# Cross attention: the order of the values product, the turns and the output copy

## The diff under test

Two program orders change inside the loop over units; no instruction's shape changes. On TensorE values(m-1) comes ahead of turns(m), and the two waits that turns(m) had for the copies of TP are left to values(m-1), which has the same ones. On ScalarE the output copy(m-1) comes ahead of the turned half(m).

```diff
@@ tensor @@
                 for m in range(NU):
                     if m + 2 < NU:
                         scores(m + 2)
+                    if m:
+                        values(m - 1)
                     pe.wait_ge(probs_ready, m + 1)
-                    if m:
-                        pe.wait_ge(turned_act, m)
-                        pe.wait_ge(turned_dve, m)
                     for h in range(2):
                         for k in range(2):
                             for t in range(2):
                                 ins = pe.transpose(TP[:, h, k, t * P:(t + 1) * P], PN[:, m % 2, 2 * h + t, k * P:(k + 1) * P], ident[:, 0:P])
                         ins.then_inc(turned, 1)
-                    if m:
-                        values(m - 1)
                 values(NU - 1)
@@ scalar @@
                 for m in range(NU):
                     if m + 1 < NU:
                         exps(m + 1)
+                    if m:
+                        out_copy(m - 1)
                     act.wait_ge(turned, 2 * m + 1)
                     if m >= 2:
                         act.wait_ge(out_ready, m - 1)
                     act.activation(PT[:, m % 2, 0], TP[:, 0], ACT.Copy).then_inc(turned_act, 1)
-                    if m:
-                        out_copy(m - 1)
                 out_copy(NU - 1)
```

## The program it belongs to

```python
q = (x @ Wq).reshape(B, Nq, HEADS, DIM_HEAD)
k = (context @ Wk).reshape(B, context.shape[1], HEADS, DIM_HEAD)
v = (context @ Wv).reshape(B, context.shape[1], HEADS, DIM_HEAD)
sim = jnp.einsum('bihd,bjhd->bhij', q, k) * SCALE
attn = jax.nn.softmax(sim, axis=-1)
out = jnp.einsum('bhij,bjhd->bihd', attn, v)
out = out.reshape(B, Nq, HEADS * DIM_HEAD)
return out @ Wo + bo
```

## Where the time went without the edit

| what | us |
|---|---|
| median of three runs | 2358.69 (2357.36 to 2365.65) |
| span of the profiled execution | 2354.3 |
| TensorE matmul busy, whole span | 2101.9 |
| first and last start of a turn's matmul (L1073) | 577.2 and 683.1 |
| GpSimd multiplication to PN (L1116), one | 1.892 |
| turned half by ScalarE (L1102), one | 0.597 |
| turned half by VectorE (L1145), one | 0.691 |
| granted TensorE clock, 560 to 580 / 580 to 600 / 600 to 700 us | 0.86 / 0.97 / 1.00 |

### One profiled run, no edit

The page is one execution under the profiler, slowest core; times in us unless marked ns, Lnnn a source line. Parts: engine busy times, 40 slices in busy tenths (PEclk is TensorE's granted clock), DMA queues, the critical chain, the costliest instruction groups (busy, mean ns, idle before and its releaser), DMA issues. The chain is left out here.

```text
span 2354.3 us, 33922 instructions
## 1 busy us (share of the span) xinstructions
PE 2101.9 (89%) x12230; PEld 1455.0 (62%) x12230; DVE 1593.6 (68%) x4159; ACT 1002.9 (43%) x2133; POOL 886.1 (38%) x545
## 2 busy tenths in 40 slices
PE   8688888899996899698996888999898899999996
PEld 3255555554663799466483444448556788888886
DVE  6799999833657112556128996706687988888886
ACT  2498988623866231365425775241102221222110
POOL 0298888401642895333103665414211111110110
PEclk9799999999998999899997999999999999999998
DMA  3131111000005567300101000020300000000001
GB/s 103 47 94 50 50 50 47 17 12 1 1 1 194 188 227 231 117 2 2 61 1 43 1 1 23 21 81 1 143 1 3 1 1 1 1 1 1 1 1 37
DMA packets 63514, 109.35 MB, mean 46 GB/s; under 512 B 12530, under 2 KB 44146, under 8 KB 61620
## 3 DMA queue, kind: packets, MB, share of 16 engines
q1 hardware_dynamic: 61812, 102.99, 13.4%
q0 software_dynamic: 1536, 4.20, 0.5%
HBM read 94.19 MB, written 12.98 MB: 46 GB/s over the span
## 5 line engine op out<-in xcount | busy, mean ns | idle before, releaser
L781 POOL TENSOR_TENSOR XT<-mamba_DU,scan_BS 128x1024 f32<-128x1024 f32 x128 | 299.2, 2361 | 141.9 <-DMA scan_BS<-mamba_rows 104.2
L910 DVE TENSOR_TENSOR_SCAN scan_H<-scan_AB,XT 128x512 f32<-128x512 f32 x256 | 296.4, 1209 | 7.9 <-POOL XT L781 4.9
L3291 PE MATMUL ex_HP<-XT,pe_DOWN 128*128 128x256 f32 x1024 | 250.1, 391 | 6.0 <-PEq L3027 5.2
L3352 ACT ACTIVATE ex_GH<-ex_HP 128x512 f32<-128x512 f32 x128 | 76.5, 599 | 380.8 <-PE ex_HP L3291 346.1
L3322 PE MATMUL ex_OP<-pe_UP,ex_GH 128*128 128x256 f32 x1024 | 231.5, 380 | 0.0
L795 PEld LDWEIGHTS scan_TP<-ident,scan_H 128*128 128x128 f32 x1024 | 120.6, 142 | 156.8 <-DVE scan_H L910 79.8
L840 ACT ACTIVATE scan_AB<-mamba_E,mamba_AA 128x510 f32<-128x510 f32 x256 | 198.7, 776 | 37.2 <-DVE scan_H L910 32.9
L3291 PEld LDWEIGHTS ex_HP<-XT,pe_DOWN 128*128 128x128 f32 x1024 | 194.3, 194 | 31.8 <-issue 5.4
L3322 PEld LDWEIGHTS ex_OP<-pe_UP,ex_GH 128*128 128x128 f32 x1024 | 194.1, 190 | 26.2
L804 PE MATMUL scan_YT<-mamba_BC,ident 128*128 128x512 f32 x384 | 199.0, 601 | 4.1 <-ACT scan_YS L856 2.3
L3378 POOL TENSOR_TENSOR ex_AS<-ex_AS,pe_IV 128x512 f16<-128x512 f16 x32 | 52.9, 1682 | 363.4 <-DVE ex_AS L3426 363.4
(11 more groups left out here) (452 smaller groups left out, 4390.2 us busy)
## 6 DMA issues: line engine op xcount, KB each, us to landing
moe_W<-in_L_ffn_w SPq DMA_DIRECT2D x32, 1024.0 KB, 7.6
scan_BS<-mamba_rows SPq DMA_DIRECT2D x64, 256.0 KB, 3.2
pe_DOWN<-in_L_ffn_down SPq DMA_DIRECT2D x1, 4096.0 KB, 12.9
pe_UP<-in_L_ffn_up SPq DMA_DIRECT2D x1, 4096.0 KB, 22.3
moe_dispatch<-moe_BOTH SPq DMA_DIRECT2D x1, 2560.0 KB, 13.8
experts_XE<-moe_dispatch SPq DMA_DIRECT2D x16, 160.0 KB, 2.4
moe_answers<-experts_YE SPq DMA_DIRECT2D x16, 160.0 KB, 3.6
XT<-in_xT SPq DMA_DIRECT2D x4, 512.0 KB, 5.8
```

Source lines behind the costliest of these rows:

```text
L781: pool.tensor_tensor(BU[:, r % 2, cs], tokens(DU, cs, r // DS), row, ALU.mult).then_inc(bu_ready, 1)
L910: v.tensor_tensor_scan(H[:, r % 2, c], AB[:, n % 2, :], BU[:, r % 2, c], 0.0, ALU.mult, ALU.add).then_inc(h_ready, 1)
L3291: ins = pe.matmul(HP[:, n % 2, a, :], DOWN[:, k, 2 * q + a, :], XT[:, k, b * BLK:(b + 1) * BLK], start=(k == 0), stop=(k == KD - 1))
```

## Measured

About level: a run takes 0.48% less time than it did.

| | before | after |
|---|---|---|
| median of 20 runs each, us | 2358.13 | 2349.97 |
| lowest to highest, us | 2352.83 to 2386.97 | 2347.64 to 2363.79 |
| ratio | | 0.9952, 95% interval 0.9930 to 0.9975 |
| profiled span, us | 2354.3 | 2351.8 |
| attention stage: first scores to first output product, us | 570.3 to 686.1 = 115.8 | 574.7 to 683.0 = 108.3 |

The kernel is faster, by 8.2 us between the medians and by 5.9 to 16.5 us by the interval of the ratio. The stage of the change itself is 7.5 us shorter. The profiled spans differ by only 2.5 us mostly because the stage began 4.4 us later in the execution profiled after (574.7 against 570.3), ahead of anything that the change touches.

What follows compares the result with a forecast made beforehand. The prediction took TensorE's own 3.11 us a unit to bound the attention stage after the change. 9.5 us saved on turns, less about 1 us for clock and pipeline filling, gave 2358.7 - 8.5 = 2350 us, range 2346 to 2357.

Steps and rivals of the forecast that it cites:

- TensorE's own scores, turns and values: Cross attention after the change: TensorE's work of 1.07, 1.02 and 1.02 us, 3.11 us a unit, should bound the stage.
- a loop through the output copy and the exponentials: Cross attention, over two units: exponentials to turns 4.31 us, turns and values 2.1, output copy 0.3; about 6.75 us causes the gap.
- Its allowance for after: Cross attention's two-unit loop after the change: 5.5 us, at most 5.9 with VectorE's maxima ahead of the reciprocals, under TensorE's 6.22.
- the term of 9.5: TensorE's turns in cross attention: 31 units fall from 105.9 us to 96.4 at 3.11 each, 9.5 less.
- The 1 us: Cross attention: the slower clock at the start and the filling of the pipeline keep back about 1 us of gain.
- The way to end slower: Cross attention: VectorE's copy of TP comes 0.5 us after scores end in every unit; 3.6 us a unit, kernel 2365 us.

## Afterwards

### Why the prediction was right, and where it was not

- **The time: right, and closer than it could know.** 2350 us was forecast, 2349.97 measured. The agreement to 0.03 us is luck: single executions of the changed kernel took 2347.6 to 2363.8 us, and the stage gained 7.5 us where 8.5 was forecast.
- **What bounds the stage after the change: right.** The prediction said that TensorE's own scores, turns and values, 3.11 us a unit, would bound it in place of 3.38. Turns start exactly 3.11 us apart after the change, with no idle time ahead of any of TensorE's instructions in the middle.
- **Which loop made the gap: wrong.** The prediction said that the gap comes from a loop through the output copy and the exponentials, about 6.75 us long, and took the maxima into account only for after. That loop is about 6.61 us: with the maxima left out alone two units took 6.25, with the four exponentials together 0.36 us shorter than before. The one that closed last, at 6.76, leads from the turns over values, the next scores and VectorE's maxima to the reciprocals, which stand behind the maxima in VectorE's program though they need nothing of them. With the output copy moved a unit later, which takes values out of ScalarE's loop alone, two units still took 6.76 us. With the maxima left out as well they took 6.22, with TensorE's order unchanged. The forecast held in spite of this because values, the 1.02 us that the change takes away, lay in both loops. That was luck: moving the output copy, an edit aimed at the loop it named, brought nothing in the middle of the stage. Its allowance for after, at most 5.9 us with the maxima ahead of the reciprocals, did cover the right loop: 5.74.
- **The main cause of the gain** is TensorE's order: next scores no longer stand behind values, so maxima, reciprocals and GpSimd's multiplication start 1.02 us earlier after the turns. The loop closes in 626.17 - 620.49 + 0.06 = 5.74 us instead of 6.76, below TensorE's own 6.22. TensorE's part alone gave a stage of 108.3 us, the same as the whole change, against 115.8 before.
- **ScalarE's part.** The prediction did not tell the two parts apart. ScalarE's order adds nothing beside TensorE's (108.3 us with and without it), and alone it costs 6.3 us, since its turned half then waits for values and two units take 7.11 us.
- **The size: one term too large, by a misread row.** The sum was 105.9 us for 31 units, less 31 x 3.11 = 96.4, so 9.5 us, less 1 us for the slower clock and the filling of the pipeline: 8.5. Measured in the stage: 7.5. The 105.9 runs to the start of the last single matmul of the last unit's turns; from the first unit's turns to the last unit's, 31 units, are 105.17 us, 3.39 each and not 3.42. So the term of 9.5 should have been 8.8. The 1 us was nearly right: after the change 31 units took 97.65 us, 1.24 more than 96.41, since the first unit took 4.68 (1.57 over 3.11, with values ahead of its turns while the pipeline fills, partly at the lower clock) and the last two 5.89 (0.33 under 6.22).
- **The way to end slower did not come.** It asked for VectorE's copy of TP to come late for values. The copy ends at 622.31 and values start at 622.58, so 0.27 us are left, and TensorE does not wait.

### What to carry to other kernels

When an engine has a gap in every second turn of a loop that alternates two buffers, write down every closed path over two turns, with the steps that program order alone puts into it, before naming one: here two differed by 0.15 us, and mending the shorter one brought nothing. The best single move is to take out what both contain, up to the point where the bounding engine's own work is longer. Price the first and last turns one by one, as they take back part of the gain.

### What the runs showed of the hardware

**A tiny VectorE instruction can last until GpSimd's big one ends.** Scaling 128x4 numbers took 0.17 us in the kernels before and after. With the output copy a unit later and the reciprocals left out, it took 1.76, 1.36 or 1.08 us where GpSimd's multiplication (1.90 us) had started 0.16, 0.56 or 0.84 us ahead of it, and each time both ended within 0.02 us. VectorE's copy of TP, which reads PSUM, stayed at 0.68 to 0.69 us in the same kernel. The Trainium skill, page "SBUF — State Buffer", section "Who interferes with whom", says that VectorE and GpSimd share a pair of ports, that tensor_scalar can take it in a 2-port mode when its operands meet the conditions for that, and that whoever comes second fully blocks for the whole instruction; the trace agrees. In the kernel before, GpSimd waits for the reciprocals, which stand behind the scaling on VectorE, and so the two never met.

**An exponential without a bias tile is shorter.** Over 128x256 elements it took 0.38 to 0.41 us without the tile of maxima and 0.47 to 0.50 with it, 0.09 us each. VectorE's work on the maxima is not the reason: the exponential at 624.07 of the kernel before also took 0.47, and the next maxima started at 624.85.

**TensorE's clock can cost more in a later stage than the change gains.** In the routing, a later stage, the granted clock came back to 1.00 soon in the kernel after, but stayed at 0.50 in the profiled execution of the kernel with the maxima left out. Windows of 10 us of the kernel after, then of that one (columns: window, busy us of PE, PEld, DVE, ACT and POOL, granted clock, DMA share, GB/s):

```profile
740.00:750.00 10.00, 10.00 (x19) 2.66 (x17) 9.21 (x25) 10.00 (x22) 5.61 (x6) 0.88 1.05 379
750.00:760.00 10.00, 10.00 (x33) 4.70 (x33) 9.59 (x21) 10.00 (x22) 7.56 (x9) 1.00 0.38 137
```

```profile
730.00:740.00 10.00, 10.00 (x13) 3.01 (x11) 7.59 (x22) 10.00 (x24) 4.53 (x5) 0.50 1.05 377
740.00:750.00 10.00, 10.00 (x14) 3.00 (x12) 5.29 (x12) 10.00 (x22) 7.56 (x9) 0.50 0.43 154
...
770.00:780.00 10.00, 10.00 (x18) 4.29 (x18) 1.99 (x3) 0.00 (x0) 0.00 (x0) 0.50 0.00 0
```

Without the maxima TensorE is busy for all of each window, at the lower of its two levels (1.2 GHz) for 50 us on end, and does about half the matmuls a window (x18 against x33). The routing's matmuls, 128x512, took 1061 ns there and 693 in the kernel before (medians). These and the 128x256 ones behind them started over 52 us there and over 30 in the kernel before; the 22 us more are twice what leaving out the maxima had saved in the attention stage (10.9). The profiled execution with the maxima left out and the output copy a unit later, at a mean granted clock of 0.946, shows the same 0.50 in the same windows; the six other profiled executions are back at 1.00 two windows after the first of these matmuls or sooner.

Ten of ten executions of the kernel without maxima had a mean granted clock of 0.944 to 0.946 and took 2371.84 to 2381.21 us. Six of 31 executions of the kernel before had the same low mean clock (0.943 to 0.947) and took 2382 to 2388 us, none of 20 of the changed kernel and none of ten with TensorE's part alone; whether the change makes it rarer was not tested. A shorter stage ahead of the routing is not needed for it: it came in seven of ten executions with the output copy a unit later, whose stage was only 0.7 us shorter than before, and in five of ten with ScalarE's order alone, whose stage was 6.3 us longer. The Trainium skill, page "TensorE: Matmul & The Clock Gate", section "Part 1: The HAM clock gate", describes a gate that passes half or all of the clock by how busy TensorE has been. The two levels agree with the trace. That the lower one stayed through windows in which TensorE is shown as busy throughout differs from that rule, and here the measurement decides; what brought it was not tested. Executions with a low mean clock took 20 us and more over the fastest of their kernel, wherever a kernel had both, and make medians and ratios of whole kernels spread by more than the attention stage does; so the effect of each part was read from the stage's own times.
